# Listing the expert blocks of a mixture-of-experts layer in two parts: 96 blocks during the last token tiles, 48 among the first block pairs

**Trace summary.** The page is one execution under the profiler, slowest core; times in us unless marked ns, Lnnn a source line. Parts: engine busy times, 40 slices in busy tenths (PEclk is TensorE's granted clock), DMA queues, the critical chain, the costliest instruction groups (busy, mean ns, idle before and its releaser), DMA issues. The chain is left out here.

```text
span 1192.3 us, 40439 instructions
## 1 busy us (share of the span) xinstructions
PE 987.2 (83%) x11747; PEld 734.6 (62%) x11748; DVE 920.7 (77%) x2809; ACT 758.8 (64%) x2268; POOL 547.9 (46%) x1110
## 2 busy tenths in 40 slices
PE   4888998889889988998899889988998388888820
PEld 2566666667667666776676666766766256665610
DVE  2588888888888888888888888888888434454448
ACT  3687777777777777777777777777675134444400
POOL 2144444444444444444444444444444347777740
PEclk9999999999999999999999999999899689999965
DMA  4000000000000000000000000000002133333349
GB/s 165 10 20 17 17 17 22 17 17 17 22 17 17 17 22 17 17 17 21 18 17 17 20 20 17 17 19 20 15 14 53 40 94 102 106 104 104 104 146 312
DMA packets 69214, 55.15 MB, mean 46 GB/s; under 512 B 10432, under 2 KB 63424, under 8 KB 69184
## 3 DMA queue, kind: packets, MB, share of 16 engines
q1 hardware_dynamic: 50944, 31.58, 9.4%
q0 software_dynamic: 8704, 17.91, 4.5%
q10 hardware_dynamic: 9536, 5.30, 1.5%
HBM read 32.66 MB, written 24.20 MB: 48 GB/s over the span
## 5 line engine op out<-in xcount | busy, mean ns | idle before, releaser
L961 POOL TENSOR_SCALAR var_ln<-mv_ln 128x1 f32<-128x1 f32 x192 | 36.3, 189 | 342.5 <-DVE mv_ln L724 338.1
L352 PE MATMUL PS<-k_x,q_x 32*128 32x480 f32 x512 | 140.9, 627 | 61.8 <-ACT z_s L600 61.8
L993 POOL DMA_INDIRECT sent_rows<-rows_sent,row_i x128 | 130.5, 1019 | 94.3 <-DVE row_i L846 70.1
L589 ACT ACTIVATE e_x<-PS 120x512 f32<-120x512 f32 x256 | 147.6, 613 | 34.4 <-PE PS L364 28.7
L1007 POOL DMA_INDIRECT made_rows<-rows_out,rows_in x144 | 137.9, 957 | 64.6 <-issue 38.1
L739 DVE TENSOR_TENSOR z_x<-PS,max_x 128x960 f32<-128x960 f32 x128 | 147.4, 1152 | 8.1
L364 PE MATMUL PS<-pack_first,z_x 128*120 128x128 f32 x1024 | 150.7, 282 | 1.6 <-DVE z_x L739 1.6
L732 DVE TENSOR_REDUCE max_x<-PS 128x8 f32<-128x960 f32 x128 | 147.2, 1150 | 2.5 <-PE PS L352 2.4
L364 PEld LDWEIGHTS PS<-pack_first,z_x 128*120 128x120 f32 x1024 | 119.1, 142 | 14.2 <-issue 12.3
L600 ACT ACTIVATE z_s<-PS,nmax_s 128x64 f32<-128x64 f32 x512 | 111.6, 329 | 20.4 <-DVE nmax_s L751 20.3
L964 POOL TENSOR_TENSOR rstd_ln<-var_ln,minus_half 128x1 f32<-128x1 f32 x192 | 106.4, 554 | 30.0 <-POOL var_ln L961 29.8
(11 more groups left out here) (145 smaller groups left out, 2381.8 us busy)
## 6 DMA issues: line engine op xcount, KB each, us to landing
rows_in<-sent_rows SPq DMA_DIRECT2D x144, 64.5 KB
back<-made_rows SPq DMA_DIRECT2D x32, 256.0 KB, 5.1
X<-x SPq DMA_DIRECT2D x64, 64.0 KB, 1.8
out<-X ACTq DMA_DIRECT2D x32, 128.0 KB, 4.6
ctx_now<-ctx SPq DMA_DIRECT2D x64, 60.0 KB, 1.8
made_rows<-rows_out,rows_in POOLq DMA_INDIRECT x144, 2.3
w_up<-gate_up SPq DMA_DIRECT2D x1, 2048.0 KB, 8.0
sent_rows<-rows_sent,row_i POOLq DMA_INDIRECT x128, 2.4
```

The lines of the kernel that those rows point to most:

```text
L352: mm = pe.matmul(SC[1 - half][:, b, 0:4 * SK], q_x[32 * g:32 * g + 32, :], k_x[32 * g:32 * g + 32, :, :].rearrange("p h k -> p (h k)"), st ...
L589: nc.scalar.activation(e_x[0:SK, 4 * c:4 * c + 4, :], TR[c % 2][0:SK, :].rearrange("p (h q) -> p h q", q=P), ACT.Exp, scale=1.0 / XD ** 0. ...
L993: nc.gpsimd.indirect_dma_start(sent[:, :], bass.IndirectOffsetOnAxis(row_i[:, s:s + 1], 0), rows_sent[:, s, :], None).then_inc(S["f_sent"] ...
```

**Old kernel.**

| what | before |
|---|---|
| time, median of 3 runs | 1192.54 us (1192.21 to 1193.56) |
| profiled execution: its own time, and its span | 1194.14 us, span 1192.3 us |
| busy: TensorE, VectorE, ScalarE, GpSimd | 987.2, 920.7, 758.8, 547.9 us |
| last `down` product of the tiles ends | 944.42 us |
| `tail` (rows taken by each expert) written | 944.65 to 944.80 us |
| VectorE's list of blocks, `count` to `table` | 944.72 to 949.35 us |
| single steps of that list (L894, L895, L897) start at | 947.41, 947.60, 947.80 us |
| first pair: TensorE turns its rows | 954.72 us |
| TensorE at the reduced clock (0.50 granted) | 940 to 960 us; 0.77 in 930 to 940, 0.87 in 960 to 970, 1.00 in 970 to 1030 |
| VectorE busy in 900 to 910, 910 to 920, 920 to 930 | 8.72, 8.56, 7.34 us |
| TensorE and GpSimd busy in 970 to 1030 | 52.43, 44.17 us |

**Reference program.**

```python
def _L0_ffn_ref(x, router_w, gate_up_w, down_w, ...):      # x is layer-normed, N = 8192 tokens
    logits = jnp.einsum('btc,ec->bte', x, router_w)
    top_vals, top_idx = jax.lax.top_k(logits, 2)
    gates = jax.nn.sigmoid(top_vals)
    ...
    gu = jnp.einsum('nc,ech->neh', xf, gate_up_w)
    gate, up = jnp.split(gu, 2, axis=-1)
    h = jax.nn.silu(gate) * up
    out_all = jnp.einsum('neh,ehc->nec', h, down_w)
    moe = jnp.einsum('ne,nec->nc', w_full, out_all)        # w_full holds the two gates of a token
    ...
    return moe + shared
```

**Patch.** The list is made in two parts. During steps 62 to 66 VectorE lists 96 blocks (48 pairs) from the counts after 58 tiles, which are enough to make at least that many full blocks for any routing; the steps are spread over two places of each tile step, and TensorE turns this part in step 66. SyncE loads the first eight pairs as soon as this part stands in the table and the rows of the first 58 tiles are in DRAM. Then SyncE alone issues all 16 tail fills (before, SyncE and ScalarE issued eight each, and four of SyncE's lay between its loads), and then loads pairs 8 to 15. The rest of the list (48 blocks, 24 pairs) is made on VectorE in front of its work of pairs 0 to 8, turned by TensorE at pair 11 and put into the table at VectorE's pair 12; the loads from pair 16 on wait for it, for all fills and for all scattered rows. The order of the blocks changes: partly filled blocks come last.

```diff
...
+FIRST = 96
+MAGIC = 1.5 * 2.0 ** 23
...
         def fill_tail(eng, e):
 
             r = eng.value_load(tail[0:1, e:e + 1], min_val=0, max_val=DUMMY - P)
-            eng.dma_start(sent[bass.ds(r, P), :], A["c_fill"][e * P:(e + 1) * P, :].bitcast(F32)).then_inc(S[f"tail{e // 2}"], 16)
+            eng.dma_start(sent[bass.ds(r, P), :], A["c_fill"][e * P:(e + 1) * P, :].bitcast(F32)).then_inc(S["t_filled"], 16)
...
             sp.wait_ge(S["zeroed"], 16 * SPARE)
-            sp.wait_ge(S["t_tail"], 1)
-            for e in range(0, E // 2, 2):
-                fill_tail(sp, e)
-            sp.wait_ge(S["f_sent"], 32 * TILES)
-            sp.wait_ge(S["t_table"], 1)
-
             def load(j, u):
                 both = sp.value_load(entry(0, j), min_val=0, max_val=PLACES * PLACES - 1)
                 for a, r in enumerate((both % PLACES, both // PLACES)):
                     sp.dma_start(rows_in[:, u, a, :], sent[bass.ds(r * P, P), :]).then_inc(S[f"e_in{u}"], 16)
 
 
+            sp.wait_ge(S["t_table"], 1)
+            sp.wait_ge(S["f_sent"], 32 * (LOOP_TO - SKEW["ffn"]))
             for j in range(RING):
-                if j < E // 2:
-                    sp.wait_ge(S[f"tail{j}"], 32)
                 load(j, j)
-                if E // 2 + 2 * j < E:
-                    fill_tail(sp, E // 2 + 2 * j)
-            with sp.Fori(1, PAIRS // RING) as r:
+            sp.wait_ge(S["t_tail"], 1)
+            for e in range(E):
+                fill_tail(sp, e)
+            for u in range(RING):
+                sp.wait_ge(S[f"e_out{u}"], 32)
+                load(RING + u, u)
+            sp.wait_ge(S["f_sent"], 32 * TILES)
+            sp.wait_ge(S["t_filled"], 16 * E)
+            sp.wait_ge(S["t_table"], 2)
+            with sp.Fori(2, PAIRS // RING) as r:
                 for u in range(RING):
                     sp.wait_ge(S[f"e_out{u}"], r * 32)
                     load(r * RING + u, u)
...
+                if isinstance(i, int) and i == LAST_STEP - 1:
+                    pe.wait_ge(S["x_z"], 2 * TILES)
+                    rows_of(1, FIRST)
...
+            def rows_of(part, blocks):
+
+                pe.wait_ge(S["t_offsets"], part)
+                for r in range(2):
+                    mm = pe.transpose(M2[0:1, r * PAIRS:r * PAIRS + blocks // 2], entries[0:blocks // 2, r:r + 1], ident[0:blocks // 2, 0:blocks // 2])
+                mm.then_inc(S["t_rows"], 1)
+
             steps_of(pe, step)
-
-
-            pe.wait_ge(S["t_full"], 1)
-            pe.matmul(M3[:, 0:E], tri[:, 1, :], full[:], start=True, stop=True).then_inc(S["t_blocks"], 1)
-            pe.wait_ge(S["t_offsets"], 1)
-            for r in range(2):
-                mm = pe.transpose(M2[0:1, r * PAIRS:(r + 1) * PAIRS], entries[0:PAIRS, r:r + 1], ident[0:PAIRS, 0:PAIRS])
-            mm.then_inc(S["t_rows"], 1)
 
 
...
+                if static and j == 11:
+                    rows_of(2, BLOCKS - FIRST)
+                if static and j == 15:
+                    pe.wait_ge(S["t_table"], 2)
...
-            act.wait_ge(S["t_tail"], 1)
-            for e in range(1, E, 2):
-                fill_tail(act, e)
...
+            def summed_up(sums, n):
+
+                for k, by in enumerate((1, 2, 4, 8)):
+                    dve.wait_ge(S["t_step"], n + k)
+                    nc.vector.tensor_tensor(sums[:, (k + 1) % 2, E:], sums[:, k % 2, E:], sums[:, k % 2, E - by:2 * E - by], ALU.add).then_inc(S["t_step"], 1)
+
+            def list_first(p):
+
+                if p == 0:
+                    dve.wait_ge(S["f_base"], LOOP_TO - SKEW["ffn"])
+                    nc.vector.tensor_tensor(count[:], base[:], base0, ALU.subtract).then_inc(S["t_step"], 1)
+                if p == 1:
+                    dve.wait_ge(S["t_step"], 1)
+                    nc.vector.tensor_scalar(blocks[:], count[:], 1.0 / P, (0.5 - P / 2) / P, ALU.mult, ALU.add).then_inc(S["t_step"], 1)
+                if p == 2:
+                    dve.wait_ge(S["t_step"], 2)
+                    nc.vector.tensor_scalar(ends[:, 0, E:], blocks[:], MAGIC, MAGIC, ALU.add, ALU.subtract).then_inc(S["t_step"], 1)
+                if p == 3:
+                    dve.wait_ge(S["t_step"], 3)
+                    nc.vector.tensor_scalar(weight[:], ends[:, 0, E:], -1.0, float(REGION // P), ALU.mult, ALU.add).then_inc(S["t_step"], 1)
+                    summed_up(ends, 4)
+                if p == 4:
+                    dve.wait_ge(S["t_step"], 8)
+                    nc.vector.tensor_tensor(past[:], block_no.rearrange("p (t a) -> p t a", a=1).to_broadcast([P, 2, E]), ends[:, 0:1, E:].to_broadcast([P, 2, E]), ALU.is_ge).then_inc(S["t_step"], 1)
+                if p == 5:
+                    dve.wait_ge(S["t_step"], 9)
+                    nc.vector.tensor_reduce(of[:], past[:], AX.X, ALU.add).then_inc(S["t_step"], 1)
+                    dve.wait_ge(S["t_step"], 10)
+                    nc.vector.tensor_tensor(past[:], past[:], weight[:].rearrange("p (a e) -> p a e", a=1).to_broadcast([P, 2, E]), ALU.mult).then_inc(S["t_step"], 1)
+                if p == 6:
+                    dve.wait_ge(S["t_step"], 11)
+                    nc.vector.tensor_reduce(at[:], past[:], AX.X, ALU.add).then_inc(S["t_step"], 1)
+                if p == 7:
+                    dve.wait_ge(S["t_step"], 12)
+                    nc.vector.tensor_tensor(at[:], block_no, at[:], ALU.add).then_inc(S["t_step"], 1)
+                if p == 8:
+                    dve.wait_ge(S["t_step"], 13)
+                    nc.vector.scalar_tensor_tensor(out=entries[:, 0:1], in0=at[:, 1:2], scalar=float(PLACES), in1=at[:, 0:1], op0=ALU.mult, op1=ALU.add).then_inc(S["t_step"], 1)
+                    nc.vector.scalar_tensor_tensor(out=entries[:, 1:2], in0=of[:, 1:2], scalar=float(E), in1=of[:, 0:1], op0=ALU.mult, op1=ALU.add).then_inc(S["t_step"], 1)
+                    dve.wait_ge(S["t_step"], 15)
+                    dve.sem_inc(S["t_offsets"], 1)
+                if p == 9:
+                    dve.wait_ge(S["t_rows"], 1)
+                    nc.vector.tensor_copy(table[:, :, 0:FIRST // 2], M2[0:1, 0:2 * PAIRS].rearrange("p (r j) -> p r j", j=PAIRS)[:, :, 0:FIRST // 2]).then_inc(S["t_table"], 1)
+
+            def list_rest(p):
+
+                if p == 0:
+                    nc.vector.tensor_scalar(clipped[:], ends[:, 0, :], float(FIRST), None, ALU.min).then_inc(S["t_step"], 1)
+                    nc.vector.tensor_tensor(count[:], base[:], base0, ALU.subtract).then_inc(S["t_step"], 1)
+                if p == 1:
+                    dve.wait_ge(S["t_step"], 17)
+                    nc.vector.tensor_tensor(taken[:, 0:E], clipped[:, E:], clipped[:, E - 1:2 * E - 1], ALU.subtract).then_inc(S["t_step"], 1)
+                    nc.vector.tensor_scalar(blocks[:], count[:], 1.0 / P, (P / 2 - 0.5) / P, ALU.mult, ALU.add).then_inc(S["t_step"], 1)
+                if p == 2:
+                    dve.wait_ge(S["t_step"], 19)
+                    nc.vector.tensor_scalar(blocks[:], blocks[:], MAGIC, MAGIC, ALU.add, ALU.subtract).then_inc(S["t_step"], 1)
+                    nc.vector.tensor_tensor(weight[:], taken[:, 1:], taken[:, 0:E], ALU.subtract).then_inc(S["t_step"], 1)
+                if p == 3:
+                    dve.wait_ge(S["t_step"], 21)
+                    nc.vector.tensor_tensor(ends_b[:, 0, E:], blocks[:], taken[:, 0:E], ALU.subtract).then_inc(S["t_step"], 1)
+                    dve.wait_ge(S["t_step"], 22)
+                    nc.vector.scalar_tensor_tensor(out=weight[:], in0=weight[:], scalar=float(REGION // P), in1=ends_b[:, 0, E:], op0=ALU.add, op1=ALU.subtract).then_inc(S["t_step"], 1)
+                if p == 4:
+                    summed_up(ends_b, 23)
+                if p == 5:
+                    dve.wait_ge(S["t_step"], 27)
+                    nc.vector.tensor_tensor(past[:], block_no.rearrange("p (t a) -> p t a", a=1).to_broadcast([P, 2, E]), ends_b[:, 0:1, E:].to_broadcast([P, 2, E]), ALU.is_ge).then_inc(S["t_step"], 1)
+                    dve.wait_ge(S["t_step"], 28)
+                    nc.vector.tensor_reduce(of[:], past[:], AX.X, ALU.add).then_inc(S["t_step"], 1)
+                if p == 6:
+                    dve.wait_ge(S["t_step"], 29)
+                    nc.vector.tensor_tensor(past[:], past[:], weight[:].rearrange("p (a e) -> p a e", a=1).to_broadcast([P, 2, E]), ALU.mult).then_inc(S["t_step"], 1)
+                    nc.vector.tensor_scalar(of[:], of[:], float(E - 1), None, ALU.min).then_inc(S["t_step"], 1)
+                    dve.wait_ge(S["t_step"], 30)
+                    nc.vector.tensor_reduce(at[:], past[:], AX.X, ALU.add).then_inc(S["t_step"], 1)
+                if p == 7:
+                    dve.wait_ge(S["t_step"], 32)
+                    nc.vector.scalar_tensor_tensor(out=at[:], in0=at[:], scalar=taken[:, 0:1], in1=block_no, op0=ALU.add, op1=ALU.add).then_inc(S["t_step"], 1)
+                if p == 8:
+                    dve.wait_ge(S["t_step"], 33)
```

(64 more changed lines are left out.)

**After the run.** New time over old: 1.019, so slower.

| | before | after |
|---|---|---|
| time, median of 4 runs | 1193.05 us (1192.21 to 1193.88) | 1216.57 us (1213.17 to 1217.55) |
| profiled execution: its own time, its span | 1194.14, 1192.3 us | 1213.17, 1211.3 us |
| ratio, 95% interval | | 1.019 (1.0175 to 1.0205) |

The change makes the kernel 1.9% slower. The profiled execution of after is the fastest of its four, so its trace can account for 19.0 us; the others were at 1216 to 1217.6 us with a granted clock of 0.925 to 0.926 instead of 0.929, and their 3 to 4 us more are not opened up here.

What follows compares the result with a forecast made beforehand. Between tiles and pairs the kernel was taken as bound by SyncE's issues. Pair 8 coming 2 us earlier, less 1.5 us for the clock and about 0.5 us for VectorE's steps, sums close to zero: 1192.8 us, range 1189.0 to 1196.8.

Steps and rivals of the forecast that it cites:

- what it does to the time of pair 8: From pair 8 to the end pairs no longer wait for loads, so the change is worth its effect on pair 8.
- the ways that the prediction names: Strongest: the clock holds through the second gap and pair 8 lands after 2 us, giving 1189.5 us; faster had chance 0.26.
- The account of the list and the loads: Between tiles and pairs: idle time moves from before pair 0 to before pair 8, with a sum close to zero.
- Pair 0 started 7.1 us earlier: After the tiles: without the list, about 4.6 us, and ScalarE's fills on the way, TensorE can start pair 0 near 946 us.
- TensorE then waited 7.83 us for pair 8: Before pair 8: TensorE has done eight pairs by about 967 us and idles for some 8 us.
- The 16 fills: On SyncE's queue between the loads of pairs 0 to 7 and 8 to 15: 1.29 us each, 20.6 us together.
- this second gap: TensorE's idle time before pair 8, some 8 us; after such thin stretches in the profile the clock fell to half.
- pair 8 was said to gain 2 us: Pair 8's load ends at 971.9 us and lands at about 975, 2 us earlier than before.
- the reduced clock: After the gap before pair 8: two or three pairs at 3.1 us instead of 2.5 give back 1.5 us.
- VectorE's added steps: VectorE's steps before pairs 7, 8 and 12 give back about 0.5 us more.
- The first part of the list: First table stands about 1 us after step 66's output at 934.5 us, as some of VectorE's 13 added 0.2 us steps intervene.
- a landing in 1.9 us: Pair 8's load, ending at 971.9 us, was to land 2 to 3.8 us later.

**Why the prediction was wrong about the time and close about the list.**

**The main cause.** The changed kernel took 1216.57 us against 1193.05 because its tile loop runs slower, not because of the list. The new list needs two cleared tiles, and their two memsets stand at the start of VectorE's program, ahead of the tile loop. With these two memsets alone, of an unused tile and without the list, the kernel took 1213.9 us (ratio 1.0171, 1.0143 to 1.0199). With the whole change, but the two memsets moved behind the loop, it took 1193.67 us (ratio 0.9999, 0.9988 to 1.0011).

**How two instructions cost 19 us.** The loop stands two instructions later in VectorE's program, and its turn, from the last operation of a step to the first of the next, took 0.69 us (median) instead of 0.57, with no other engine waited for. That is on the way that sets the step: an undisturbed step took 13.95 us instead of 13.81. In 56 steps that is 7.6 us. The longer step also met more drops of TensorE's clock: 24 instead of 14, each making a step about 1.05 us longer, which gives 10.5 us. Together 18.1 us, where the traces differ by 18.2 in that stretch and by 19.0 at the end. The medians differ by 23.5 us; the traced execution is the fastest of the changed kernel, and the other 3 to 4 us are not explained here. That a longer step is enough to bring the drops was shown by a kernel with VectorE's program unmoved, in which one operation on the step's critical way was 0.09 us longer: step 13.92 us, 23 drops, 1208.16 us.

**The step that failed.** The prediction took the tile loop as given: since the pairs follow each other without waiting from pair 8 on (the ninth pair of expert blocks, whose rows SyncE loads behind the 16 fills of partly filled blocks), the change was said to be worth what it does to the time of pair 8. That put what the change does to the more than 800 us ahead of it at nothing, without a reason; it measured 18.2 us in the tile loop, and 19.3 us at pair 8 (996.33 against 977.01 us). The two memsets are in the whole diff, and no term of the prediction is about them. They take a fraction of a microsecond, and move the loop. The range, 1189.0 to 1196.8 us, has room for errors in the terms of the list and the loads; none of the ways that the prediction names makes the loop slower.

**What held, and with what luck.** The account of the list and the loads said that TensorE's idle time would only move from before pair 0 to before pair 8, with a sum close to zero. With the loop back in its place the ratio was 0.9999 (0.9988 to 1.0011). Pair 0 started 7.1 us earlier (947.58 against 954.72 us), and TensorE then waited 7.83 us for pair 8 where some 8 were forecast. The 16 fills took 20.5 us where 20.6 were forecast. The clock did fall in this second gap (0.50 granted in 976 to 980 us); the next product with the up-weights took 1.91 us instead of 1.13. But the two terms of the sum were both too large: pair 8 was said to gain 2 us and gained 0.4 (976.65 against 977.01 us), and the reduced clock and VectorE's added steps were said to give back 2.0 us, and eight pairs later had given back 0.9 (pair 16 at 998.79 against 998.22 us). That two errors of this size cancelled is luck.

**What was off in size.** The first part of the list was forecast to stand in the table about 1 us after step 66's output of the kernel before (934.5 us), because of VectorE's added steps. In the kernel with the memsets moved it stood there at 937.2 us, 2.7 us after. The last product of the tiles ended 2.7 us later as well, at 947.16 instead of 944.42 us. In this kernel the clock fell earlier too: 0.50 granted in 930 to 940 us, against 0.77 before. How much of the 2.7 us is list and how much clock was not taken apart. SyncE's issues run on from the table to the load of pair 8, so this delay reached pair 8; a landing in 1.9 us, where 2 to 3.8 were forecast, took a part of it back.

**What stays open.** Why the turn takes 0.57, 0.69, 0.69 and 0.46 us with the loop 0, 1, 2 and 4 instructions later was not settled; the runs show only that it goes with the place. The traces put the idle time at the turn down to "issue", with no engine waited for. By the Trainium skill, "Runtime: NRT & Kernel Launch", section "Instruction fetch mechanics", a taken branch whose target is not at hand stalls until its page is fetched by DMA. No such fetch shows at these turns: the traces of the two kernels have 15 packets of the kind "instruction" on each of two queues, and none of them between 110 and 880 us of the span. So a fetch by DMA at each turn is not the cause; what else on the way from one instruction to the next depends on the place, no run here shows.

**What to carry to other kernels.**

An instruction added ahead of a runtime loop is not free because it is short: compare the step length of the untouched loop first, in both traces, before looking for the cause in the code that changed. Here 0.135 us more in a step became 7.6 us in 56 steps, and 10.5 us more through the clock. Such effects of place can be as large as the change under study (here 1175 to 1214 us from memsets of an unused tile), so a change should be judged with the loop at the same place, as by moving its set-up behind the loop.

**What the runs showed of the hardware that was not expected.**

- The turn of VectorE's loop depends on where the loop stands in its program: 0.57 us in the kernel before, 0.69 with one or two instructions more ahead of it, 0.46 with four.
- The drops of TensorE's clock from 2.4 to 1.2 GHz depend sharply on the length of the step. Counted over steps 0 to 61 of nine kernels, there are 2 or 3 of them at a step of 13.71 us, 14 at 13.81 and 13.82, 23 at 13.92, 24 to 27 at 13.95 and 13.96, though the longest wait of TensorE in an undisturbed step of the kernel before is 1.02 us. In the loops of before and after they come in twos, in one step and in the next or next but one: before in 7 such twos, 8 or 9 steps apart, after in 12, 4 or 5 steps apart. The Trainium skill, "TensorE: Matmul & The Clock Gate", section "Loop structure matters more than you think", says that the loop nest decides whether matmuls stay at the full clock. In these kernels the nest is the same and the count of drops is not, so the nest alone does not decide it here: 0.1 us more in a step was enough. In a step with a drop, the same eight transposes took longer (TensorE's timeline before, first in a step with a drop, then in one without):

```profile
142.32 1.60 PE L364 MATMUL PS<-pack_first,z_x 128*120 128x128 f32 x8
...
170.95 1.04 PE L364 MATMUL PS<-pack_first,z_x 128*120 128x128 f32 x8
```
